# Value projection of a macaron layer in seven half-size products, from normalised tokens in float16

## What was changed

V of slabs 3 to 7 is formed as V(g) = two column halves q, each of seven products m with two token tiles p: 28 groups of 8 matmuls of 128x512 in place of 16 groups of 16. The weight sums for it (s_vt) are made once, while slab 1 is in P4 and P5, from the scratch copy of the value weights, and kept in bf16 in HBM. A phase V now reads eight units, of 2048, 2048, 2048 and 1024 KB for each q, in place of four of 2048 KB. The normalised tokens of these slabs are float16, and VectorE forms four sums of them in the last four groups of P4. Two of the seven products of each half open a float32 partial that ScalarE copies out and VectorE adds to a later product. The transposes of the second feed-forward's tokens, and the statistics of the next slab's input, are spread differently.

```diff
--- before.py
+++ after.py
@@ -53,6 +53,8 @@
     NSLAB = L // SLAB
     NSL = SEQ * NSLAB
+    FIRST = min(1, NSL - 1)
+    VALUES = FIRST + 2
     nc = bass.Bass("TRN2", target_bir_lowering=False)
     dx = nc.dram_tensor("x", [SEQ * L, D], F32, kind="ExternalInput").ap()
...
@@ -93,7 +96,7 @@
         add_phase(("H", g), range(H))
         add_phase(("P1", g + 1), range(4))
         add_phase(("P4", g), range(4))
-        add_phase(("V", g + 1), range(4))
+        add_phase(("V", g + 1), range(8 if g + 1 >= VALUES else 4))
         if g + 2 < NSL:
             add_phase(("P5", g), range(4))
@@ -104,11 +107,12 @@
     add_phase(("P5", NSL - 1), range(4))
     NU = len(units)
     PLAIN = {"V": (dwv, s_v), "H": (dwh, s_h), "P4": (dwo, s_o)}
-    FIRST = min(1, NSL - 1)
     def seven(phase):
         kind, g = phase
+        if kind == "V":
+            return g >= VALUES
         return (kind == "P1" and g > FIRST) or (kind == "P5" and g >= FIRST and g != NSL - 2)
     OPERAND = ("A11", "A12", "S2", "S3", "S1", "A22", "S4")
@@ -156,6 +160,8 @@
         (kind, g), b = units[n]
         if kind == "H":
             return unit_of[("H", late(b)), b]
+        if kind == "V" and seven((kind, g)):
+            b = b // 4 + (2 if b % 4 == 3 else 0)
         return unit_of[(kind if kind in PLAIN else "P1", 0), b]
@@ -185,7 +191,7 @@
         if seven(phase):
             q, m, _ = product(k)
-            return unit_of[phase, 2 * q + (m >= 4)]
+            return unit_of[phase, 4 * q + m // 2 if phase[0] == "V" else 2 * q + (m >= 4)]
         return unit_of[phase, col(phase, k)]
     bank_of = {}
...
@@ -373,9 +386,14 @@
         def summed(i):
             return nb[:].bitcast(F16)[:, i * 2048:(i + 1) * 2048].rearrange("p (i s) -> p i s", s=256)
-        def operand(g, m, p):
+        def summed_x(i):
+            return sums[:, i * 2048:(i + 1) * 2048].rearrange("p (i s) -> p i s", s=256)
+
+        def operand(kind, g, m, p):
             cs = slice(p * 128, (p + 1) * 128)
+            if kind == "L" and OPERAND[m][0] == "S":
+                return summed_x(int(OPERAND[m][1]) - 1)[:, :, cs]
             return {"A11": quarter(g, 0, 0), "A12": quarter(g, 0, 1), "A22": quarter(g, 1, 1), "S3": quarter(g, 1, 0),
                     "S1": summed(0), "S2": summed(1), "S4": summed(2)}[OPERAND[m]][:, :, cs]
@@ -384,7 +402,10 @@
         def emptied(phase, k):
-            on_act = phase[0] == "V" or (phase[0] == "H" and k % 3 == 0)
+            if phase[0] == "V" and seven(phase):
+                on_act = product(k)[1] in (0, 2, 3, 6)
+            else:
+                on_act = phase[0] == "V" or (phase[0] == "H" and k % 3 == 0)
             return (SD if on_act else VD).of("ev", phase, k)
         def place(n):
@@ -433,6 +454,12 @@
         SUMS = (2, 4, 6, 8, 10, 12, 14, 15)
+
+
+        TERMS = (4, 6, 12, 15)
+
+
+        TERMS2 = (1, 4, 8, 11)
         RAW = {1: ("m0", "x0"), 2: ("n0", "m1"), 3: ("x1",), 4: ("n1",), 5: ("m2",), 6: ("x2",), 7: ("n2",),
@@ -523,6 +550,9 @@
                     cross("C", g - 1, 1)
                 if kind == "V" and g > 0 and b == 1:
                     cross("C", g - 1, 2)
+                    if not seven((kind, g)):
+                        cross("C", g - 1, 3)
+                if kind == "V" and seven((kind, g)) and b == 2:
                     cross("C", g - 1, 3)
             def write_back(n):
@@ -553,7 +583,15 @@
                         if is_kept(before):
                             e.wait_ge(*WB[place(before)].of(before))
                         e.wait_ge(*WB[place(kept)].of(kept))
-                        if not seven((kind, g)):
+                        if kind == "V" and seven((kind, g)):
+                            q, part = b // 4, b % 4
+                            if part in (1, 2):
+                                for i in range(2):
+                                    e.wait_ge(*TW[i].of("V", q, 2 + i))
+                            source = (s_v[q], s_vt[q][:, 8192:16384], s_vt[q][:, 0:8192], s_v[q + 2][:, 4096:8192])[part]
+                            e.dma_start(out=buf(n)[:, 0:4096 if part == 3 else 8192], in_=source
+                                        ).then_inc(*RL[place(n)].up(n, by=16))
+                        elif not seven((kind, g)):
                             e.dma_start(out=buf(n)[:, 0:cols], in_=scratch[b]).then_inc(*RL[place(n)].up(n, by=16))
                         elif b % 2 == 0:
                             for half in range(2):
@@ -627,6 +665,25 @@
                 e.dma_start(out=s_t[q].rearrange("p (c w) -> p c w", c=4)[:, :, half * 2048:(half + 1) * 2048],
                             in_=tern8[half][:].rearrange("p (c w) -> p c w", c=4)).then_inc(*TW[half].up(q, by=16))
+            def term_back(j):
+
+                q, c = j // 4, j % 4
+                cs = slice(c * 1024, (c + 1) * 1024)
+                if j >= 2:
+                    e.wait_ge(*TW[j % 2].of("V", (j - 2) // 4, (j - 2) % 4))
+                for i in range(2):
+                    e.dma_start(out=term[j % 2][:, i * 2048:(i + 1) * 2048].rearrange("p (c w) -> p c w", c=2),
+                                in_=s_v[q + 2 * i].rearrange("p (c w) -> p c w", c=2)[:, :, cs]
+                                ).then_inc(*(TL[j % 2].up("V", j, by=16) if i else TL[j % 2].up(by=16)))
+
+            def term_out(j):
+
+                q, c = j // 4, j % 4
+                e.wait_ge(*VD.of("VT4", j))
+                e.dma_start(out=s_vt[q].rearrange("p (c w) -> p c w", c=4)[:, :, c * 1024:(c + 1) * 1024],
+                            in_=term[j % 2][:].rearrange("p (c w) -> p c w", c=4)
+                            ).then_inc(*TW[j % 2].up("V", q, c, by=16))
+
             for b in range(4):
                 if b == 1:
                     for n in range(4):
@@ -646,6 +703,11 @@
                             tern_out(0, half)
                         e.wait_ge(*TD.of("fat", ("P4", 0), 15))
+                    if g == FIRST + 2:
+                        for n in aside:
+                            e.wait_ge(*WB[place(n)].of(n))
+                        term_back(0)
+                        term_back(1)
                     for t in range(TPS):
                         e.dma_start(out=xe(t), in_=xrows[g * TPS + t]).then_inc(*XE[t].up(g, by=16))
                     if g == FIRST + 1:
@@ -654,6 +716,11 @@
                             tern_back(1, half)
                         for half in range(2):
                             tern_out(1, half)
+                    if g == FIRST + 2:
+                        for j in range(8):
+                            term_out(j)
+                            if j < 6:
+                                term_back(j + 2)
                     e.wait_ge(*VD.of("ev", ("P5", g - 2), groups(("P5", g - 2)) - 1))
                     load_x(g)
                 for h in range(H):
...
@@ -756,7 +823,8 @@
                 for k in range(28):
                     q, m, p = product(k)
                     n = unit_at(phase, k)
-                    if p == 0 and m in (0, 4):
+                    block = BLOCK[m] % 2 if phase[0] == "V" else BLOCK[m]
+                    if p == 0 and (m in (0, 4) or (phase[0] == "V" and m in (2, 6))):
                         e.wait_ge(*landed(n))
                     if q == 0 and m < 2 and crossed(kind, g):
                         e.wait_ge(*XT[p].of(kind, g))
@@ -768,11 +836,11 @@
                     for i in range(8):
                         if q == 0 and p == 0 and m < 2 and i % 2 == 0 and not crossed(kind, g):
                             e.wait_ge(*SD.of("xT", kind, g, 4 * m + i // 2))
-                        mm = e.matmul(bank(phase, k), operand(g, m, p)[:, i, :],
-                                      buf(n)[:, BLOCK[m] * 4096 + i * 512:BLOCK[m] * 4096 + (i + 1) * 512],
+                        mm = e.matmul(bank(phase, k), operand(kind, g, m, p)[:, i, :],
+                                      buf(n)[:, block * 4096 + i * 512:block * 4096 + (i + 1) * 512],
                                       start=OPENS[m] and i == 0, stop=i == 7, skip_group_check=True)
                     mm.then_inc(*TD.up("fat", phase, k))
-                    if p == 1 and m in (3, 6):
+                    if p == 1 and (m in (3, 6) or (phase[0] == "V" and m in (1, 5))):
                         TD.note("unit", n)
                     if after is not None:
                         after(k)
...
@@ -897,7 +965,10 @@
                 heads(g)
                 ffn(("P1", g + 1), "A", lambda k, g=g: tail(g, k))
                 fat(("P4", g), "Y", lambda k, g=g: after_output(g, k))
-                fat(("V", g + 1), "L")
+                if seven(("V", g + 1)):
+                    strassen(("V", g + 1), "L")
+                else:
+                    fat(("V", g + 1), "L")
                 if g + 2 < NSL:
                     ffn(("P5", g), "C")
             g = NSL - 1
@@ -968,7 +1039,8 @@
                 for t in range(TPS):
```

(120 more changed lines are left out.)

## The program it belongs to

```python
def layer(x):                                   # x: 16 x 2048 x 2048, D = 2048, 16 heads of 128
    x = x + 0.5 * ffn(layernorm(x))             # phase P1
    x = x + attn(layernorm(x))                  # phases V, H, P4
    return x + 0.5 * ffn(layernorm(x))          # phase P5

def ffn(x):                                     # weights to -1, 0, 1; tokens to 8-bit integers
    alpha = mean(abs(W))
    w_q = clip(round(W / alpha), -1, 1)
    beta = max(abs(x), axis=-1) / 127
    return (clip(round(x / beta), -127, 127) @ w_q.T) * alpha * beta

def attn(x):                                    # gated linear attention
    q, k, v, g = x @ Wq.T * 128**-0.5, x @ Wk.T, x @ Wv.T, log_sigmoid(x @ Wg.T)
    for t in tokens:                            # per head
        S = S * exp(g[t])[:, None] + outer(k[t], v[t])
        y[t] = q[t] @ S
    return (layernorm(y) * gamma + beta) @ Wo.T
```

## Where the time went without the edit

| | before |
|---|---|
| time, median of 2 runs | 3365.07 us (3348.4 to 3381.75) |
| time of the profiled execution | 3311.66 us |
| its span (slowest core; all cores 3297.7 to 3310.0) | 3310.0 us |
| PE busy | 3191.4 us, 96% |
| VectorE busy | 2228.9 us, 67% |
| ScalarE busy | 719.9 us, 22% |
| granted TensorE clock, by core | 0.993 to 0.995 |
| HBM traffic over the span | 199 GB/s |
| chain that ended last | PE 88%, DMA 5%, DVE 4%, issue 2% |

### One profiled run, no edit

The page is one execution under the profiler, slowest core; times in us unless marked ns, Lnnn a source line. Parts: engine busy times, 40 slices in busy tenths (PEclk is TensorE's granted clock), DMA queues, the critical chain, the costliest instruction groups (busy, mean ns, idle before and its releaser), DMA issues.

```text
span 3310.0 us, 48115 instructions; the slowest of 8 cores (3297.7 to 3310.0 us)
## 1 busy us (share of the span) xinstructions
PE 3191.4 (96%) x16994; PEld 1524.5 (46%) x16994; DVE 2228.9 (67%) x3999; ACT 719.9 (22%) x1290; POOL 57.9 (2%) x108
## 2 busy tenths in 40 slices
PE   1989999999999999999999999999999999999999
PEld 1434544445444454445444454444544445444544
DVE  6637668567884778747786578846787477826655
ACT  5412311022201222112221223002221122212210
POOL 0000000000000000000000000000000000000000
PEclk9999999999999999999999999999999999999999
DMA  9899869699777869586486766866586764754443
GB/s 282 183 220 198 169 144 263 220 218 207 200 216 196 212 199 224 173 232 170 152 238 188 210 171 186 221 196 196 165 212 186 231 178 156 204 166 154 132 165 134
DMA packets 347643, 643.02 MB, mean 194 GB/s; under 512 B 277664, under 2 KB 277696, under 8 KB 305936
## 3 DMA queue, kind: packets, MB, share of 16 engines
q1 hardware_dynamic: 332576, 546.36, 55.1%
q0 software_dynamic: 14832, 93.58, 16.8%
HBM read 573.82 MB, written 83.89 MB: 199 GB/s over the span
## 4 chain that ended last, share of the span: by engine, by line
PE 88%; DMA 5%; DVE 4%; issue 2%; SPq 1%; ACT 1%; another core or an unknown queue 0%; DVEq 0%; ACTq 0%; POOLq 0%
PE pj L848 38%; PE pj L719 31%; PE pj L771 11%; PE pT L771 3%; DMA ring<-wh 2%; DMA ring<-wo 1%; DVE bnL L998 1%; SPq L483 1%; DMA fw<-fw 1%; PE pP L822 1%; PE pY L832 1%; PE pA L801 1%; PE pY L835 1%; DMA ring<-s_v 1%; DVE vy L971 0%
## 5 line engine op out<-in xcount | busy, mean ns | idle before, releaser
L848 PE MATMUL pj<-xT,ring 128*128 128x512 bf16 x6144 | 1367.8, 380 | 21.8 <-DMA ring<-wh 20.4
L719 PE MATMUL pj<-ring,xT 128*128 128x512 bf16 (+1 forms) x4864 | 1063.8, 381 | 12.9 <-DMA ring<-s_v 4.8
L848 PEld LDWEIGHTS pj<-xT,ring 128*128 128x128 bf16 x6144 | 590.3, 98 | 703.3 <-issue 31.3
L719 PEld LDWEIGHTS pj<-ring,xT 128*128 128x128 bf16 (+1 forms) x4864 | 475.6, 98 | 584.8 <-issue 23.6
L1041 DVE TENSOR_TENSOR_SCAN Cs<-rest_s,lsg 128x512 f32<-128x512 bf16 x128 | 156.7, 1224 | 319.7 <-ACT lsg L1430 319.3
L771 PE MATMUL pj<-ring,xT 128*128 128x512 fp8e4 x1152 | 263.3, 379 | 1.0 <-DVE res L1197 0.9
L1427 ACT ACTIVATE lsg<-pj 128x512 f32<-128x512 f32 x128 | 76.6, 598 | 700.3 <-PE pj L848 693.5
L771 PE MATMUL pj<-ring,nb 128*128 128x512 fp8e4 x864 | 198.3, 379 | 4.8 <-DVE ost L1204 4.2
L771 PEld LDWEIGHTS pj<-ring,xT 128*128 128x128 f16 x1152 | 111.0, 98 | 134.3 <-issue 5.7
L1418 ACT CAST vy<-pY 128x512 bf16<-128x512 f32 x128 | 75.1, 587 | 414.7 <-PE pY L835 389.2
L1082 DVE TENSOR_TENSOR qt<-pj,E 128x512 bf16<-128x512 f32 x128 | 88.5, 692 | 108.6 <-PE pj L848 108.6
(11 more groups left out here) (164 smaller groups left out, 2751.6 us busy)
## 6 DMA issues: line engine op xcount, KB each, us to landing
ring<-s_h SPq DMA_DIRECT2D x102, 1536.0 KB, 7.2
ring<-s_v SPq DMA_DIRECT2D x28, 2048.0 KB, 8.4
ring<-s_o SPq DMA_DIRECT2D x28, 2048.0 KB, 10.9
ring<-s_t SPq DMA_DIRECT2D x48, 1024.0 KB, 7.1
ring<-wh POOLq DMA_DIRECT2D x26, 1536.0 KB, 18.8
ring<-s_f SPq DMA_DIRECT2D x36, 1024.0 KB, 5.0
s_h<-ring SPq DMA_DIRECT2D x16, 1536.0 KB, 19.8
out<-ost SPq DMA_DIRECT2D x92, 256.0 KB, 5.7
```

Of the source, the lines that this page charges most:

```text
L719: return e.matmul(bank(phase, k), xt[:, ic * SLAB + t * 128:ic * SLAB + (t + 1) * 128], buf(n)[:, ic * 512:(ic + 1) * 512], start=ic == 0, ...
L848: mm = e.matmul(bank(phase, 3 * h + j), buf(n)[:, ic * 384 + j * 128:ic * 384 + (j + 1) * 128], xt[:, ic * SLAB:(ic + 1) * SLAB], start=ic ...
```

## Timing with the edit

Change in run time: +2.0%.

The kernel after took 3398.63 us (median of 11 runs) beside 3365.07 us before (10 runs); by the undisturbed runs alone (the medians also count runs in which a die had a lower granted clock) the ratio is 1.0204, 95% interval 1.0149 to 1.0259. The change made the kernel slower, by about 2%; whether by a little more or a little less than 2% is not settled. Its profiled execution took 3411.09 us, with a span of 3409.7 us; the cores ended between 3344.1 and 3409.7 us, at a granted clock of 0.977 to 0.989.

The account below looks back on a forecast made before the run. TensorE, busy 96% of the span, was taken to bound the kernel where the change acts. Matmuls saved, new waits and weight sums gave -34.6 + 20 + 3 = about -12 us: 3350 us predicted, range 3312 to 3382 us.

Parts of the forecast that it names:

- The gain of the matmuls: In each of five changed phases V, 32 fewer matmuls of 0.216 us end it 6.9 us earlier, 34.6 us in all.
- The cost of the weight sums: Making the weight sums, a one-time job, was taken to add 3 us once.
- The waits in the changed phases: In each changed phase V, late loads and VectorE's late adds cost 4 us of new waits, 20 us in five.
- The strongest way to the other side: In V, three later transposes each hold SyncE's queue 8 us; TensorE waits 11 us a phase; 20 us slower, near 3385 us.

## Afterwards

### Why the prediction was wrong

The kernel became 2.0% slower (1.5 to 2.6%); forecast were 3350 us, a small gain of about 12 us on the execution. The main cause is the making of the weight sums, a one-time job that was priced at 3 us: the stretch in which it runs (the output and second feed-forward products of slab 1, the values of slab 2 and the heads of slab 2) went from 337.8 to 375.8 us. With this job alone added to the kernel before, the kernel was 1.32% slower (1.03 to 1.60%); with it taken out of the kernel after, the loss shrank to 0.6% (0.3 to 0.9%). Those 0.6% are the second cause: the five changed phases of values, which were to give a gain, took 294.1 us in place of 276.3.

The forecast added up 34.6 us saved, 20 us of new waits in five phases and 3 us for the sums, 12 us of gain in all. By stages of the traces it is 34.6 us saved, 52 us of new waits and 38 us for the sums, 56 us of loss. So the cost of the sums was put 35 us too low and the waits 32 us too low, and either one by itself would have turned the forecast gain into a loss.

- **The gain of the matmuls: right.** The forecast was 32 fewer matmuls of 0.216 us, 6.9 us a phase, 34.6 us in five. With the transposes taken out of the changed phases these took about 51 us each, 48.4 us of it for the 224 matmuls and 2.6 us for waits on VectorE and ScalarE, in place of 55.3 us.
- **The cost of the weight sums: 3 us forecast, 38 us measured. This is the first step that failed.** It was taken without a row. The job loads 8 MB and stores 8 MB in 1 MB chunks through two buffers, while the same DMA engines carry weights, transposes of tokens, early loads of the next input and output stores. With the same traffic but no subtraction and no wait of VectorE for a chunk, the stretch still took 367.0 us, so about 29 of the 38 us come from the traffic: the DMA share in the values of slab 2 rose from 0.66 and 0.57 in its halves to 1.08 and 1.03, the median transpose landed after 18.4 us in place of 6.9, single transposes held SyncE's queue for 16.5 and 14.6 us, and VectorE waited 28.6 us for transposed tokens. The other 9 us or so come with VectorE's part of the job: 22 us of subtractions, and standing, in program order, at chunks that have not landed (32.1 us in four waits on the slowest core), with ScalarE and TensorE behind it. (The Trainium skill, "DMA: Bandwidth & Descriptors", section "Issuing engines are not separate DMA queues", says that transfers from any engine run on the same 16 DMA engines and interleave; this agrees: GpSimd issued the chunks, and SyncE's transposes landed after 18.4 us in place of 6.9.)
- **The waits in the changed phases: the mechanism was right, the size not; this is the second step that failed.** The forecast saw that the transposes for the second feed-forward hold SyncE's queue ahead of the load of the phase's fifth ring unit (a buffer of weights), with about 5 us of wait there, 1 us at the seventh unit and 1 us for a bank that VectorE empties late. That list comes to 7 us; the sum took 4 us for everything new in a phase, without a reason. With 7 us its gain would have been gone. Measured were 10 to 11 us: a changed phase took 58.5 to 59.5 us, 48.4 us of it for its matmuls. On the slowest core one such phase, of 60.2 us, had 6.7 us of waits for three ring units (the forecast had 6 us), 1.7 us for matmuls at half the clock behind a wait of 3.49 us (not in the forecast), 2.5 us of waits for VectorE and ScalarE (the forecast had 1 us), and, by subtraction, about 1 us at the ends of the interrupted streams of matmuls.
- **Why the units came late: loads and transposes together.** Without the transposes, whole loads left no wait for a unit, and the five changed phases took 255.9 us; with half the bytes and all transposes they took 256.6 us. As changed they took 294.1 us, 38 us more. With each transpose moved one place later in SyncE's order they took 281.9 us, which won back 12 of these 38 us, and the waits moved to the seventh unit and to the next product's first, with the DMA engines at a share of 0.99 to 1.08. How the rest divides between the queue held in issue and the engines' full share is open, as the two runs without waits for units changed both.
- **The strongest way to the other side was half seen.** The forecast named 11 us of waits in each phase and an end near 3385 us. Those waits came, with 18 us lost in the five phases, but the larger loss beside them, the 38 us of the weight sums, was not in that story.
- **Open:** on two of the six cores with complete records in the trace of the kernel after, the phases between the heads of slab 0 and the stretch took 38 to 39 us longer than on the other four, ahead of any changed work on those cores, with single waits of 16 to 18 us for a transpose of keys. One core showed such an excess (19 us in the heads of slab 1) with the weight sums alone added to the kernel before, and one (39 us) with the sums' traffic but without the subtractions; the other traces show none of this kind. In two runs of the kernel before single cores ended about 60 and 75 us later than most others as well, so it is not put down to the change, but its cause is not known.

### What to carry to other kernels

A saving of TensorE time that is paid in weight bytes must be checked in the stage where it acts: here 14 MB a phase, in 48 us, fit by themselves, and stopped fitting when 2 MB of token transposes shared the engines and the queue. Price one-time preparation like any other stage, by bytes over what the DMA engines have left in that stretch, as 16 MB put beside phases such as the values of slab 2, whose DMA share was already 0.6, cost 38 us where five phases could save 34.6 at best. When a list of waits has been worked out, put the whole list into the sum: here 7 us were listed and 4 us were counted. And an engine that waits in program order for a prepared chunk can pass the wait on to everyone who waits for its later work; here that and its subtractions were 9 of the 38 us.

### What the runs showed of the hardware

- The time that a DMA transpose of one 128x2048 tile spends in issue went with what was in flight, in one phase of values each: 1.9 us for the first in the phase, 4.7 to 5.9 us for the next three beside half-size loads, 5.9 to 9.1 us beside whole ones; and up to 16.5 us beside the traffic of the weight sums. The next load in the same queue was issued only when it had ended, as at 1821.49 + 5.93 us and 1827.58 us.
- Behind a wait of 3.49 us the granted clock fell to 0.50, the lower of its two levels, which cost 1.7 us on 16 matmuls on top of the wait. The length of the wait alone did not decide it: behind 2.47 us on another core it was 0.50 too, and behind 3.75 us in a later phase of the first core it stayed at 1.00. Such slow stretches stood in 23 of 30 changed phases.
- Float16 tokens against bf16 weights ran at the same 0.216 us a matmul as bf16 on both sides: eight took 1.72 to 1.73 us from start to start.
